# Last head pair of a gated cross-attention block: VectorE normalises two softmax units earlier, GpSimd's last output-weight rest waits for the softmax, and the feed-forward rows are transposed through four banks

## The chip, the core and the metric

The kernel runs on one core of one Trainium2 chip. Its time is device microseconds (us) of the execution. PE is TensorE, DVE is VectorE, ACT is ScalarE, POOL is GpSimd, SP is the engine whose queue issues the DMAs.

## What is computed

The reference, cut to what matters here:

```python
def attention(h, ctx, mask, bias, ln_weight, w_q, w_k, w_v, w_out):   # 8 x 128 rows of 512, 32 heads of 128
    q, k, v = (rmsnorm(h) * ln_weight) @ w_q.T, ctx @ w_k.T, ctx @ w_v.T   # split into heads
    score = where(mask, q @ k.T + bias, -inf)
    return h + where(mask, softmax(score), 0) @ v @ w_out.T

def ffn(y, base_W, gate_W, lora_A, lora_B):               # 28 experts, rank 8, two experts per row
    top_vals, top_idx = top_k(y @ gate_W.T, 2)
    gates = zeros(28).at[top_idx].add(softmax(top_vals))
    return y @ base_W.T + einsum(gates * 2 * (y @ lora_A.T), lora_B)

x = x + tanh(g_xattn) * attention(layernorm(x), ...)
x = x + tanh(g_ffn)   * ffn(layernorm(x), ...)
```

## The kernel before

Each float32 factor is split into a part "hi", written by ScalarE as a rounded copy, and a rest "lo", written by VectorE or GpSimd as the difference (`rest`, `rest_at`, `rest_xf`), and each product is three matmuls (hi hi, hi lo, lo hi). The 32 heads are worked on as 16 pairs; pair `a` has four units `u` of 512 columns (two heads, two halves of the batch). Every engine has its own program, written out by hand in order, and semaphores that count finished steps set what waits for what. So the order of calls in the VectorE program is the order in which VectorE works.

The change is in the last pair, `LAST` = 15, where the steady loop has ended:

- **TensorE**, in this order: the values of pair 14 (`values`, four times `pv`), then `open_out(0)`, `turn(15, 0)`, `open_out(1)`, `pv(15, 0)`, `turn(15, 1)`, `open_out(2)`, `pv(15, 1)`, `turn(15, 2)`, `open_out(3)`, `pv(15, 2)`, `turn(15, 3)`, `last_out(0)`, `last_out(1)`, `pv(15, 3)`, `last_out(2)`, `last_out(3)`, `open_out(4)` to `open_out(7)`, and `last_out(4)` to `last_out(7)` with `turn_xf(0)` to `turn_xf(3)` between them, then `logits(0)` to `logits(3)` and the feed-forward products. `open_out(b)` is pair 14's share of output tile `b` and needs pair 14's rests (`at_split`); `turn(15, u)` transposes the softmax of unit `u` into the bank `turn_ps` and needs VectorE's `normalise(15, u)` (`probs_done`); `pv(15, u)` needs VectorE's copy of it, `copy_turned(15, u)`; `last_out(b)` for b below 4 needs pair 15's rests of units 0 and 1. `open_out(1)` also takes the bank of pair 14's unit 2, and so waits for `rest_at(14, 2)`.
- **VectorE**: `add_bias(15, u)` (two instructions: score plus bias, and a maximum over rows), `normalise(15, u)` (a reciprocal L1401, a small product L1403 and a 512-column product L1406, all from SBUF), `copy_turned` (L1418), `rest_at(14, u)` and `last_rest(u)` (L1424, one input in PSUM), `residual(i)` (L1501, a scalar_tensor_tensor with both tensors in SBUF), `last_out(i)` and `statistics(i)` (L1508, L1513), and for the feed-forward `rest_xf(i)` (L1169).
- **GpSimd**: four weight rests, then `rest(WO, LAST)` (L571, 1024 columns, SBUF to SBUF), the rest of pair 15's output weights, as soon as ScalarE has written the hi part. `last_out` on TensorE waits for it, and so does SP's reload of that slot, behind which SP issues the loads of x tiles 4 to 7.
- **The feed-forward rows**: ScalarE normalises row tile `i` (`norm_xf`, L1086), TensorE transposes it (`turn_xf`, L2048), ScalarE writes the hi part out of the bank (`lead_xf`, L1091) and VectorE the rest (`rest_xf`). The tiles alternate between the banks `score_ps[0]` and `score_ps[1]`, so `turn_xf(2)` waits for `rest_xf(0)`. `logits` writes to `turn_ps` (tiles 0 and 1) and `pv_ps` (2 and 3).

Of the kernel before, what the change touches and what calls it, by code (L numbers as in the profile page):

```python
# [16 lines left out]
F32 = mybir.dt.float32  # L17
# [3 lines left out]
ALU = mybir.AluOpType  # L21
# [3 lines left out]
P = 128  # L25
B, S, D = 8, 128, 512
# [21 lines left out]
G = B // 2  # L48
# [16 lines left out]
def build(nc, x, ctx_t, weights, v_weights, bias, mask, g_x, g_f, ln_w, out):  # L65
    ctx = ExitStack()
    with ctx:
        def sb(name, shape, dt=F32):
            return ctx.enter_context(nc.sbuf_tensor(name, shape, dt))

        def sem(name):
            return ctx.enter_context(nc.semaphore(name))

        def bank(name):
            return ctx.enter_context(nc.psum_tensor(name, [P, 512], F32))


        xt_hi, xt_lo = sb("xt_hi", [P, C, T], F32R), sb("xt_lo", [P, C, T], F32R)
# [17 lines left out]
        ident = sb("ident", [P, P])  # L96
# [16 lines left out]
        score_ps = [bank(f"score_ps{i}") for i in range(2)]  # L113
# [85 lines left out]
        xf = v_sb[:, :, :].rearrange("p (i n) d -> p i (n d)", n=2)  # L199
# [79 lines left out]
        acc_done = sem("acc_done")  # L279
        mask_done, comb_done, tanh_done = sem("mask_done"), sem("comb_done"), sem("tanh_done")  # L280
# [10 lines left out]
        xf_done, xf_turned, xf_hi_done, xf_lo_done = sem("xf_done"), sem("xf_turned"), sem("xf_hi_done"), sem("xf_lo_done")  # L291
# [266 lines left out]
        def _(pool):  # L558
# [8 lines left out]
            def rest(k, p, hi=None, lo=None):  # L567

                hi, lo = (w_hi[:, k, :], w_lo[:, k, :]) if hi is None else (hi, lo)
                pool.wait_ge(w_hi_done[k], p + 1)  # L570
                pool.tensor_tensor(lo, w_raw[:, k, :], hi.bitcast(F32), ALU.subtract).then_inc(w_lo_done[k], 1)  # L571
# [177 lines left out]
            for k in (WV, WK, WQ):  # L749
                rest(k, 1)  # L750
            rest(WO, LAST - 1)
            rest(WO, LAST, *wo_last)
            for g in range(2):
                inverse_root(3 + g, slice(g * G, (g + 1) * G), 1)
# [4 lines left out]
        def _(act):  # L759
# [328 lines left out]

            def lead_xf(i):
                act.wait_ge(xf_turned, i + 1)  # L1090
                act.activation(xt_hi[:, :, i * P:(i + 1) * P], score_ps[i % 2][:, :].rearrange("p (c s) -> p c s", c=C),  # L1091
                               ACT.Copy).then_inc(xf_hi_done, 1)

            def exp_gap(g):
# [30 lines left out]
        def _(dve):  # L1125
# [41 lines left out]
            def rest_xt(i, hi_done, lo_done, banks):  # L1167
                dve.wait_ge(hi_done, i + 1)
                dve.tensor_tensor(xt_lo[:, :, i * P:(i + 1) * P], banks[i % len(banks)][:, :].rearrange("p (c s) -> p c s", c=C),  # L1169
                                  xt_hi[:, :, i * P:(i + 1) * P].bitcast(F32), ALU.subtract).then_inc(lo_done, 1)  # L1170
# [213 lines left out]
            def add_bias(a, u):  # L1384

                j, t = u % HP, u // HP
                dve.wait_ge(scores_done, a * UNITS + (u + 1))
                if isinstance(a, int) and a == 0:

                    dve.wait_ge(q_stored[u // 2, u % 2], 16 * NQ)  # L1390
                dve.wait_ge(comb_done, a * HP + (j + 1))
                dve.tensor_tensor(probs[:, u, :, :], score_banks[u][:, :].rearrange("p (b s) -> p b s", b=BU),
                                  comb[:, j, t * BU:(t + 1) * BU, :], ALU.add).then_inc(biased, 1)
                dve.wait_ge(biased, a * UNITS + (u + 1))
                dve.tensor_reduce(neg_max[:, u, :], probs[:, u, :, :], AX.X, ALU.max, negate=True).then_inc(max_done, 1)  # L1395

            def normalise(a, u):

                t = u // HP
                dve.wait_ge(exp_done, a * UNITS + (u + 1))  # L1400
                dve.reciprocal(row_scale[:, u, :], row_sum[:, u, :]).then_inc(scaled, 1)  # L1401
                dve.wait_ge(scaled, a * (2 * UNITS) + (2 * u + 1))
                dve.tensor_tensor(row_scale[:, u, :], row_scale[:, u, :], row_any[:, t * BU:(t + 1) * BU],  # L1403
                                  ALU.mult).then_inc(scaled, 1)
                dve.wait_ge(scaled, a * (2 * UNITS) + (2 * u + 2))
                dve.tensor_tensor(probs[:, u, :, :], probs[:, u, :, :],  # L1406
                                  row_scale[:, u, :].unsqueeze(2).to_broadcast([P, BU, S]), ALU.mult).then_inc(probs_done, 1)
# [7 lines left out]
            def copy_turned(a, u):  # L1415

                dve.wait_ge(turned, u + 1)
                dve.tensor_copy(probs_t[:, u // HP, :, (u % HP) * BU:(u % HP + 1) * BU, :].rearrange("p a b q -> p b a q"),  # L1418
                                turn_ps[:, :].rearrange("p (b a q) -> p b a q", b=BU, a=NB)).then_inc(turn_copied, 1)

            def rest_at(a, u, hi=at_hi, lo=at_lo):
                dve.wait_ge(at_hi_done, a * UNITS + (u + 1))
                to = (slice(0, P), u % HP, half(u // HP))
                dve.tensor_tensor(lo[to], pv_bank(a, u)[:, :], hi[to].bitcast(F32), ALU.subtract).then_inc(at_split, 1)  # L1424
# [61 lines left out]
            add_bias(LAST, 0)  # L1486
            add_bias(LAST, 1)
            add_bias(LAST, 2)
            rest_at(LAST - 1, 0)
            rest_at(LAST - 1, 1)  # L1490
            add_bias(LAST, 3)


            dve.wait_ge(tanh_done, 1)

            dve.wait_ge(acc_done, B * LAST)

            def residual(i):

                dve.wait_ge(x2_in[i], 16)  # L1500
                dve.scalar_tensor_tensor(out=acc[:, i, :], in0=acc[:, i, :], scalar=tanh_g[:, 0:1], in1=x_again[i],  # L1501
                                         op0=ALU.mult, op1=ALU.add).then_inc(resid_done, 1)
# [67 lines left out]
            def last_rest(u):  # L1570
                rest_at(LAST, u, *at_last)
# [3 lines left out]
                return statistics(i)  # L1575

            def rest_xf(i):
                rest_xt(i, xf_hi_done, xf_lo_done, score_ps)

            normalise(LAST, 0)  # L1580
            rest_at(LAST - 1, 2)
            rest_at(LAST - 1, 3)
            normalise(LAST, 1)
            copy_turned(LAST, 0)
            normalise(LAST, 2)
            normalise(LAST, 3)
# [49 lines left out]
        def _(pe):  # L1636
            def split_product(o, lhs, rhs, terms, each=None, start=True, stop=True):


                for n in range(terms):  # L1640
                    if each:
                        each(n)
                    for m, (l, r) in enumerate(((0, 0), (1, 0), (0, 1))):
                        mm = pe.matmul(o, lhs(l, n), rhs(r, n), start=(start and n == 0 and m == 0),  # L1644
                                       stop=(stop and n == terms - 1 and m == 2))
                return mm
# [125 lines left out]
            for t in range(2):  # L1772
                wait = k_pieces(t)
                for c in range(C):
                    wait(c)
                    for j in range(HP):
                        o = proj_ps[t * HP + j][:, :]
                        at = slice(c * HP * DH + j * DH, c * HP * DH + (j + 1) * DH)
                        for n, (l, r) in enumerate(((0, 0), (1, 0), (0, 1))):
                            mm = pe.matmul(o, w2[l][:, WK, at], ct2[r][:, c, half(t)], start=(c == 0 and n == 0), stop=(c == C - 1 and n == 2))  # L1780
# [260 lines left out]
            def turn_xf(i):  # L2041

                pe.wait_ge(xf_done, i + 1)
                if i >= 2:

                    pe.wait_ge(xf_lo_done, i - 1)
                for c in range(C):
                    mm = pe.transpose(score_ps[i % 2][:, c * P:(c + 1) * P], xf[:, i % G, c * P:(c + 1) * P], ident[:, :])  # L2048
                mm.then_inc(xf_turned, 1)

            def rows(i):
# [2 lines left out]
            def logits(i):  # L2054

                pe.wait_ge(xf_lo_done, i + 1)
                if i >= G:

                    pe.wait_ge(hg_done, G)
                else:  # L2060

                    pe.wait_ge(at_split, NPH * UNITS)
                split_product(lg_ps(i), rows(i), lambda s, c: lg_w[s][:, c, :], C).then_inc(logits_done, 1)

            def base(i):
# [120 lines left out]
```

## Time and profile before

| what | value |
|---|---|
| time, median of 3 runs | 841.45 us (840.96 to 841.49) |
| the profiled execution's own time | 840.79 us |
| its span, first to last instruction | 839.0 us |
| granted TensorE clock, mean of the span | 0.991 of full speed |
| busy: PE, DVE, ACT, POOL | 819.3, 589.7, 380.1, 429.6 us |

Rows of the trace give the start and the length in us from the span's start. A figure in brackets at the end of a row is how long the engine sat idle before it, and whose work ended that wait. Matmuls are pipelined: the next one starts before the modelled end of the one ahead, so the step from one start to the next is what one costs.

### The profile page before, as it was taken

Reading aid. Unit: us, or ns where it says so; the run is one execution under the profiler, and the core shown is the slowest. Engines: PE = TensorE matmul, PEld = TensorE weight load, DVE = VectorE, ACT = ScalarE, POOL = GpSimd, SP = SyncE. Lnnn points to the kernel's source line nnn. Section 1 sums busy time; section 2 is a strip of 40 time slices with the busy share of each in tenths; the row PEclk is TensorE's granted clock in tenths of the full one; section 3 lists DMA queues with packets and bytes.
Section 4 is the critical chain, followed back from the end, with each engine's and each line's share of the span. In section 5 each row is a group of like instructions: output and inputs, shape, how many; then the busy total and the mean of one; then the engine's idle time right before and its main releaser. Section 6 shows DMA issues by size and latency. Waiting matters only on the chain.

```text
span 839.0 us, 14328 instructions
## 1 busy us (share of the span) xinstructions
PE 819.3 (98%) x4270; PEld 703.2 (84%) x4270; DVE 589.7 (70%) x1009; ACT 380.1 (45%) x1042; POOL 429.6 (51%) x402
## 2 busy tenths in 40 slices
PE   8999999999999999879999999999999999998998
PEld 7888888878888899768888888888888888887886
DVE  6985556667635346567788778877887778779852
ACT  5564444456142434364455535553456344642410
POOL 1376656670658265257744675457545764471200
PEclk9999999999999999969999999999999999999999
DMA  8246455453453545855565556555665456644002
GB/s 312 90 147 241 159 178 176 163 174 115 150 195 141 169 174 145 265 205 172 182 237 195 175 176 228 207 182 170 209 225 183 155 206 225 217 144 147 1 26 75
DMA packets 78556, 145.48 MB, mean 173 GB/s; under 512 B 7872, under 2 KB 44736, under 8 KB 76608
## 3 DMA queue, kind: packets, MB, share of 16 engines
q1 hardware_dynamic: 78528, 145.12, 51.3%
q8 instruction: 15, 0.25, 0.1%
q14 instruction: 13, 0.11, 0.0%
HBM read 94.77 MB, written 50.33 MB: 173 GB/s over the span
## 4 chain that ended last, share of the span: by engine, by line
PE 88%; DVE 3%; DMA 3%; issue 2%; ACT 2%; SPq 1%; POOL 1%; DVEq 0%; ACTq 0%; POOLq 0%
PE proj_ps L1836 17%; PE proj_ps L1644 13%; PE proj_ps L1892 12%; PE proj_ps L1911 8%; PE score_ps L1644 7%; PE score_ps L1911 5%; PE proj_ps L1712 4%; PE score_ps L1681 3%; PE proj_ps L2077 3%; PE pv_ps L1911 2%; PE turn_ps L1911 2%; PE turn_ps L1892 2%; PE pv_ps L1892 2%; PE score_ps L1712 2%; PE turn_ps L1681 2%
## 5 line engine op out<-in xcount | busy, mean ns | idle before, releaser
L582 POOL TENSOR_TENSOR comb<-mask_add,bias_sb 128x1024 f32<-128x1024 f32 x32 | 77.3, 2437 | 163.6 <-DVE attn L1406 163.6
L784 ACT ACTIVATE attn<-attn,neg_max 128x128 f32<-128x128 f32 x256 | 99.2, 391 | 35.0 <-DVE neg_max L1395 35.0
L990 ACT ACTIVATE w_hi<-w_raw 128x256 fp32r<-128x256 f32 x105 | 39.8, 413 | 103.1 <-POOL w_raw L656 70.3
L1428 DVE TENSOR_TENSOR acc<-proj_ps,acc 128x512 f32<-128x512 f32 x70 | 48.3, 690 | 37.0 <-PE proj_ps L1644 37.0
L666 POOL TENSOR_TENSOR w_lo<-w_raw,w_hi 128x256 fp32r<-128x256 f32 x105 | 73.3, 738 | 0.0
L1644 PE MATMUL proj_ps<-w_hi,tf_hi 128*128 128x512 f32 x156 | 61.1, 391 | 0.4 <-DVE tf_lo L1424 0.4
L1644 PE MATMUL proj_ps<-w_lo,tf_hi 128*128 128x512 f32 x156 | 60.7, 389 | 0.0
L1644 PE MATMUL proj_ps<-w_hi,tf_lo 128*128 128x512 f32 x156 | 60.7, 389 | 0.0
L618 POOL TENSOR_TENSOR w_lo<-w_raw,w_hi 128x256 fp32r<-128x256 f32 x60 | 46.0, 772 | 24.2 <-ACT w_hi L853 24.1
L1275 DVE TENSOR_TENSOR w_lo<-w_raw,w_hi 128x1024 fp32r<-128x1024 f32 (+1 forms) x21 | 27.9, 1345 | 38.0 <-ACT w_hi L890 38.0
L571 POOL TENSOR_TENSOR w_lo<-w_raw,w_hi 128x1024 fp32r<-128x1024 f32 x20 | 47.7, 2388 | 8.0 <-ACT w_hi L764 8.0
L1245 DVE TENSOR_TENSOR w_lo<-w_raw,w_hi 128x256 fp32r<-128x256 f32 x45 | 32.9, 732 | 26.7 <-ACT w_hi L848 26.2
L1712 PE MATMUL proj_ps<-attn,v_sb 128*128 128x128 f32 x376 | 46.5, 282 | 5.1 <-DMA attn<-block_spill 3.6
L1712 PEld LDWEIGHTS proj_ps<-attn,v_sb 128*128 128x128 f32 x376 | 44.9, 198 | 5.4 <-DMA attn<-block_spill 3.8
L1424 DVE TENSOR_TENSOR tf_lo<-proj_ps,tf_hi 128x512 fp32r<-128x512 f32 x47 | 32.0, 691 | 23.8 <-ACT tf_hi L790 21.9
L784 ACT ACTIVATION_READ_ACCUMULATOR attn<-attn,neg_max 128x1 f32 x256 | 48.7, 190 | 0.0
L890 ACT ACTIVATE w_hi<-w_raw 128x1024 fp32r<-128x1024 f32 (+1 forms) x27 | 26.4, 1002 | 43.9 <-POOL w_raw L702 21.3
L1406 DVE TENSOR_TENSOR attn<-attn,row_scale 128x512 f32<-128x512 f32 x64 | 44.3, 692 | 2.2
L1395 DVE TENSOR_REDUCE neg_max<-attn 128x4 f32<-128x512 f32 x64 | 43.9, 686 | 2.2
L853 ACT ACTIVATE w_hi<-w_raw 128x256 fp32r<-128x256 f32 x60 | 24.9, 417 | 42.3 <-PE proj_ps L1836 38.1
L693 POOL TENSOR_TENSOR w_lo<-w_raw,w_hi 128x1024 fp32r<-128x1024 f32 (+1 forms) x6 | 13.3, 2220 | 57.9 <-ACT w_hi L890 56.8
L1892 PE MATMUL proj_ps<-ct_hi,w_hi 128*128 128x512 f32 x90 | 36.8, 409 | 3.2 <-DVE tf_lo L1424 3.2
(334 smaller groups left out, 2530.8 us busy)
## 6 DMA issues: line engine op xcount, KB each, us to landing
w_raw<-in_weights SPq DMA_DIRECT2D x52, 512.0 KB, 5.5
v_sb<-v_spill SPq DMA_DIRECT2D x32, 512.0 KB, 3.7
q_spill<-attn SPq DMA_DIRECT2D x60, 256.0 KB, 3.0
qt<-q_spill SPq DMA_DIRECT2D x15, 1024.0 KB, 4.8
block_spill<-block_sb SPq DMA_DIRECT2D x30, 512.0 KB, 3.5
attn<-block_spill SPq DMA_DIRECT2D x120, 128.0 KB, 2.9
w_raw<-in_v_weights SPq DMA_DIRECT2D x12, 512.0 KB, 4.2
v_spill<-v_sb SPq DMA_DIRECT2D x12, 512.0 KB, 4.8
```

What stands on the lines that cost most here:

```text
L571: pool.tensor_tensor(lo, w_raw[:, k, :], hi.bitcast(F32), ALU.subtract).then_inc(w_lo_done[k], 1)
L582: pool.tensor_tensor(comb[:, j, :, :], mask_add[:, :, :], bias_sb[:, j:j + 1, :].to_broadcast([P, B, S]), ALU.add).then_inc(comb_done, 1)
L618: pool.tensor_tensor(columns(w_lo, WO, n), columns(w_raw, s_raw(i), n), columns(w_hi, WO, n).bitcast(F32), ALU.subtract).then_inc(qs_lo, 1)
L666: pool.tensor_tensor(columns(w_lo, slot, n), raw, columns(w_hi, slot, n).bitcast(F32), ALU.subtract).then_inc(k_lo, 1)
L784: e = act.activation(probs[:, u, i, :], probs[:, u, i, :], ACT.Exp, bias=neg_max[:, u, i:i + 1], accum_out=row_sum[:, u, i:i + 1])
L1406: dve.tensor_tensor(probs[:, u, :, :], probs[:, u, :, :], row_scale[:, u, :].unsqueeze(2).to_broadcast([P, BU, S]), ALU.mult).then_inc(pro ...
L1428: dve.tensor_tensor(acc[:, b, :], out_banks[b][:, :], acc[:, b, :], ALU.add).then_inc(acc_done, 1)
L1644: mm = pe.matmul(o, lhs(l, n), rhs(r, n), start=(start and n == 0 and m == 0), stop=(stop and n == terms - 1 and m == 2))
L1712: mm = pe.matmul(pv_bank(a, u)[:, i * S:(i + 1) * S], v_sb[:, b, j * DH:(j + 1) * DH], probs_t[:, t, :, j * BU + i, :], start=True, stop=True)
L1836: mm = pe.matmul(o[:, :], w[l][:, c, :], x[r][:, c, :], start=(start and c == 0 and m == 0), stop=(c == 1 and m == 2), skip_group_check=no ...
L1892: mm = pe.matmul(o[:, :], w[l][:, c, :], x[r][:, c, :], start=(start and c == 0 and m == 0), stop=(c == 1 and m == 2), skip_group_check=no ...
L1911: mm = pe.matmul(banks[m][:, 0:VN[g]], x[l][:, c, m * P:(m + 1) * P], w, start=(start and c == 0 and n == 0), stop=(c == 1 and n == 2), sk ...
```

## The change

It has four parts. VectorE runs `normalise(15, 0)` ahead of pair 14's rests 0 and 1, and `normalise(15, 1)` and `copy_turned(15, 0)` ahead of rests 2 and 3. The calls behind them change places too: `copy_turned(15, 1)` now stands between the normalisations of units 2 and 3, and `residual(0)` behind `copy_turned(15, 2)`. GpSimd starts `rest(WO, LAST)` only when all four units of pair 15 are normalised. The first four row tiles of the feed-forward are transposed into four banks, `score_ps[0]`, `score_ps[1]`, `turn_ps` and `pv_ps`, so `turn_xf(2)` and `turn_xf(3)` wait for pair 15's rests only, and `logits` of tiles 0 and 1 wait for `rest_xf(2)`, those of 2 and 3 for `rest_xf(3)`, since they write to these banks. No work is added or taken away.

```diff
+        def xf_ps(i):
+            return xn_ps[i] if i < G else score_ps[i % 2]
...
             rest(WO, LAST - 1)
+            pool.wait_ge(probs_done, NPH * UNITS)
             rest(WO, LAST, *wo_last)
...
             add_bias(LAST, 2)
+            normalise(LAST, 0)
             rest_at(LAST - 1, 0)
             rest_at(LAST - 1, 1)
             add_bias(LAST, 3)
-            dve.wait_ge(tanh_done, 1)
-            dve.wait_ge(acc_done, B * LAST)
+            normalise(LAST, 1)
...
-            normalise(LAST, 0)
+            dve.wait_ge(tanh_done, 1)
+            dve.wait_ge(acc_done, B * LAST)
+            copy_turned(LAST, 0)
             rest_at(LAST - 1, 2)
             rest_at(LAST - 1, 3)
-            normalise(LAST, 1)
-            copy_turned(LAST, 0)
             normalise(LAST, 2)
+            copy_turned(LAST, 1)
             normalise(LAST, 3)
-            copy_turned(LAST, 1)
-            residual(0)
             last_rest(0)
             copy_turned(LAST, 2)
+            residual(0)
             residual(1)
             last_rest(1)
...
             def turn_xf(i):
                 pe.wait_ge(xf_done, i + 1)
-                if i >= 2:
+                if i >= G:
                     pe.wait_ge(xf_lo_done, i - 1)
+                elif i >= 2:
+                    pe.wait_ge(at_split, NPH * UNITS)
                 for c in range(C):
-                    mm = pe.transpose(score_ps[i % 2][:, c * P:(c + 1) * P], ...)
+                    mm = pe.transpose(xf_ps(i)[:, c * P:(c + 1) * P], ...)
...
             def logits(i):
                 pe.wait_ge(xf_lo_done, i + 1)
...
-                    pe.wait_ge(at_split, NPH * UNITS)
+                    pe.wait_ge(xf_lo_done, i // 2 + 3)
```

VectorE's row from the third maximum of the last pair on, before (`tf_lo` are pair 14's rests, L1401 to L1406 a normalisation):

```order
L1395 TENSOR_REDUCE neg_max<-attn 128x4 [waits biased]
L1424 TENSOR_TENSOR tf_lo<-proj_ps3,tf_hi 128x512 [waits at_hi_done]
L1424 TENSOR_TENSOR tf_lo<-proj_ps0,tf_hi 128x512 [waits at_hi_done]
L1392 TENSOR_TENSOR attn<-score_ps1,comb 128x512 [waits comb_done,scores_done]
L1395 TENSOR_REDUCE neg_max<-attn 128x4 [waits biased]
L1401 RECIPROCAL row_scale<-row_sum 128x4 [waits exp_done,acc_done,tanh_done]
L1403 TENSOR_TENSOR row_scale<-row_scale,row_any 128x4 [waits scaled]
L1406 TENSOR_TENSOR attn<-attn,row_scale 128x512 [waits scaled]
L1424 TENSOR_TENSOR tf_lo<-proj_ps1,tf_hi 128x512 [waits at_hi_done]
```

The same place in the changed kernel, from just behind that maximum (its line numbers are 5 higher):

```order
L1406 RECIPROCAL row_scale<-row_sum 128x4 [waits exp_done]
L1408 TENSOR_TENSOR row_scale<-row_scale,row_any 128x4 [waits scaled]
L1411 TENSOR_TENSOR attn<-attn,row_scale 128x512 [waits scaled]
L1429 TENSOR_TENSOR tf_lo<-proj_ps3,tf_hi 128x512 [waits at_hi_done]
L1429 TENSOR_TENSOR tf_lo<-proj_ps0,tf_hi 128x512 [waits at_hi_done]
L1397 TENSOR_TENSOR attn<-score_ps1,comb 128x512 [waits comb_done,scores_done]
L1400 TENSOR_REDUCE neg_max<-attn 128x4 [waits biased]
L1406 RECIPROCAL row_scale<-row_sum 128x4 [waits exp_done]
L1408 TENSOR_TENSOR row_scale<-row_scale,row_any 128x4 [waits scaled]
L1411 TENSOR_TENSOR attn<-attn,row_scale 128x512 [waits scaled]
L1423 COPY attn<-turn_ps 128x4x4x32 [waits turned,acc_done,tanh_done]
L1429 TENSOR_TENSOR tf_lo<-proj_ps1,tf_hi 128x512 [waits at_hi_done]
```

The first normalisation has moved ahead of two rests, and the rest out of `proj_ps1`, for which `open_out(1)` waits, now stands behind the second normalisation and a copy.

VectorE's row from the last normalisation's large product on, before (`ct_lo` are pair 15's rests, L1501 the residuals):

```order
L1406 TENSOR_TENSOR attn<-attn,row_scale 128x512 [waits scaled]
L1418 COPY attn<-turn_ps 128x4x4x32 [waits turned]
L1501 SCALAR_TENSOR_TENSOR acc<-acc,tanh_g,mask_add 128x512 [waits x2_in0]
L1424 TENSOR_TENSOR ct_lo<-pv_ps,ct_hi 128x512 [waits at_hi_done]
L1418 COPY attn<-turn_ps 128x4x4x32 [waits turned]
L1501 SCALAR_TENSOR_TENSOR acc<-acc,tanh_g,mask_add 128x512 [waits x2_in1]
L1424 TENSOR_TENSOR ct_lo<-score_ps0,ct_hi 128x512 [waits at_hi_done]
```

And in the changed kernel:

```order
L1411 TENSOR_TENSOR attn<-attn,row_scale 128x512 [waits scaled]
L1429 TENSOR_TENSOR ct_lo<-pv_ps,ct_hi 128x512 [waits at_hi_done]
L1423 COPY attn<-turn_ps 128x4x4x32 [waits turned]
L1504 SCALAR_TENSOR_TENSOR acc<-acc,tanh_g,mask_add 128x512 [waits x2_in0]
L1504 SCALAR_TENSOR_TENSOR acc<-acc,tanh_g,mask_add 128x512 [waits x2_in1]
L1429 TENSOR_TENSOR ct_lo<-score_ps0,ct_hi 128x512 [waits at_hi_done]
```

Two residuals now stand together ahead of pair 15's rest of unit 1, and the copy of unit 1 has left this place.

TensorE's row around the third and fourth transposed row tile (L2048), before:

```order
L1644 MATMUL proj_ps1<-ct_lo,ct_hi 128x512
L2048 MATMUL score_ps0<-ident,v_sb 128x128 [waits xf_lo_done,xf_done]
L2048 MATMUL score_ps0<-ident,v_sb 128x128 x3
L2048 MATMUL score_ps1<-ident,v_sb 128x128 [waits xf_lo_done,xf_done]
L2048 MATMUL score_ps1<-ident,v_sb 128x128 x3
L1644 MATMUL proj_ps2<-ct_hi 128x512 [waits w_lo_done2,at_split,w_lo_done1,w_lo_done0]
```

And in the changed kernel:

```order
L1649 MATMUL proj_ps1<-ct_lo,ct_hi 128x512
L2055 MATMUL turn_ps<-ident,v_sb 128x128 [waits at_split,xf_done]
L2055 MATMUL turn_ps<-ident,v_sb 128x128 x3
L2055 MATMUL pv_ps<-ident,v_sb 128x128 [waits at_split,xf_done]
L2055 MATMUL pv_ps<-ident,v_sb 128x128 x3
L1649 MATMUL proj_ps2<-ct_hi 128x512 [waits w_lo_done2,at_split,w_lo_done1,w_lo_done0]
```

Nothing changes place here; the banks are others, and the wait for VectorE's feed-forward rests has gone from both tiles.

## Rows read from the trace of the kernel before

**Rows 1.** Chain that ended last, from 783 us: start, length, what

```profile
783.75 1.22 PE score_ps L2048 x8
...
798.94 0.87 PE score_ps L2048 x8
...
835.73 0.75 DVE attn L1567
```

**Rows 2.** Timeline of PE, last pair: start, length, line, operation [idle before, releaser]

```profile
753.57 0.47 PE L1644 MATMUL proj_ps<-w_hi,tf_hi 128*128 128x512 f32 x1 [0.37 <-DVE tf_lo L1424]
...
755.80 0.66 PE L1689 MATMUL turn_ps<-ident,attn 128*128 128x128 f32 x4 [0.63 <-DVE attn L1406]
756.40 0.50 PE L1644 MATMUL proj_ps<-w_hi,tf_hi 128*128 128x512 f32 x1
...
758.61 1.16 PE L1712 MATMUL pv_ps<-attn,v_sb 128*128 128x128 f32 x8 [0.55 <-DVE attn L1418]
...
762.58 1.16 PE L1712 MATMUL score_ps<-attn,v_sb 128*128 128x128 f32 x8 [0.98 <-DVE attn L1418]
...
763.93 0.47 PE L1644 MATMUL proj_ps<-w_hi,tf_hi 128*128 128x512 f32 x1
...
765.39 1.05 PE L1712 MATMUL score_ps<-attn,v_sb 128*128 128x128 f32 x8
766.28 0.60 PE L1689 MATMUL turn_ps<-ident,attn 128*128 128x128 f32 x4
766.64 0.48 PE L1644 MATMUL proj_ps<-ct_hi 128*128 128x512 f32 x1
```

**Rows 3.** Timeline of DVE, last pair and first feed-forward step

```profile
752.13 1.29 DVE L1424 TENSOR_TENSOR tf_lo<-proj_ps,tf_hi 128x512 fp32r<-128x512 f32 x2 [1.10 <-ACT tf_hi L790]
...
754.65 0.17 DVE L1401 RECIPROCAL row_scale<-row_sum 128x4 f32<-128x4 f32 x1
...
755.66 1.28 DVE L1424 TENSOR_TENSOR tf_lo<-proj_ps,tf_hi 128x512 fp32r<-128x512 f32 x2
...
757.87 0.68 DVE L1418 COPY attn<-turn_ps 128x512 f32<-128x512 f32 x1
...
758.67 1.51 DVE L1403 TENSOR_TENSOR row_scale<-row_scale,row_any 128x4 f32<-128x4 f32 x1
...
764.21 0.69 DVE L1418 COPY attn<-turn_ps 128x512 f32<-128x512 f32 x1 [0.43 <-PE turn_ps L1689]
...
777.02 0.75 DVE L1501 SCALAR_TENSOR_TENSOR acc<-acc,tanh_g,w_raw 128x512 f32<-128x512 f32 x1
...
785.50 1.27 DVE L1169 TENSOR_TENSOR xt_lo<-score_ps,xt_hi 128x512 fp32r<-128x512 f32 x2
```

**Rows 4.** Timeline of POOL, the output-weight rest and the two small powers

```profile
757.64 2.52 POOL L571 TENSOR_TENSOR ct_lo<-w_raw,ct_hi 128x1024 fp32r<-128x1024 f32 x1 [8.05 <-ACT ct_hi L764]
777.19 1.45 POOL L588 TENSOR_TENSOR root<-root_of,pow_half 128x4 f32<-128x4 f32 x1 [17.03 <-DVE root_of L1146]
...
790.69 1.02 POOL L588 TENSOR_TENSOR root<-root_of,pow_half 128x4 f32<-128x4 f32 x1 [1.65 <-DVE root_of L1146]
```

**Rows 5.** Timeline of PE around the transposed feed-forward rows

```profile
782.68 0.40 PE L1644 MATMUL proj_ps<-ct_lo,ct_hi 128*128 128x512 f32 x1
783.75 1.22 PE L2048 MATMUL score_ps<-ident,v_sb 128*128 128x128 f32 x8 [0.67 <-DVE xt_lo L1169]
784.73 0.47 PE L1644 MATMUL proj_ps<-ct_hi 128*128 128x512 f32 x1
```

**Rows 6.** Timeline of PE at its two longest waits inside the kernel

```profile
352.00 2.02 PE L1712 MATMUL proj_ps<-attn,v_sb 128*128 128x128 f32 x16 [1.53 <-DMA v_sb<-v_spill]
357.59 3.79 PE L1712 MATMUL proj_ps<-attn,v_sb 128*128 128x128 f32 x16 [3.56 <-DMA attn<-block_spill]
```

**Rows 7.** Stretches: busy us and instructions of PE, PEld, DVE, ACT, POOL; clock, DMA, GB/s

```profile
351.00:354.00 3.00, 2.00 (x16) 1.86 (x16) 0.00 (x0) 0.00 (x0) 0.00 (x0) 1.00 0.40 143
...
366.00:369.00 3.00, 3.00 (x8) 2.31 (x7) 2.90 (x6) 1.99 (x11) 3.00 (x3) 0.50 0.29 115
```

More of the change, by code:

```diff
@@ L1090, in lead_xf @@
                 act.wait_ge(xf_turned, i + 1)
-                act.activation(xt_hi[:, :, i * P:(i + 1) * P], score_ps[i % 2][:, :].rearrange("p (c s) -> p c s", c=C),
+                act.activation(xt_hi[:, :, i * P:(i + 1) * P], xf_ps(i)[:, :].rearrange("p (c s) -> p c s", c=C),
                                ACT.Copy).then_inc(xf_hi_done, 1)
@@ L1577, in rest_xf @@
             def rest_xf(i):
-                rest_xt(i, xf_hi_done, xf_lo_done, score_ps)
-            normalise(LAST, 0)
+                dve.wait_ge(xf_hi_done, i + 1)
+                dve.tensor_tensor(xt_lo[:, :, i * P:(i + 1) * P], xf_ps(i)[:, :].rearrange("p (c s) -> p c s", c=C),
+                                  xt_hi[:, :, i * P:(i + 1) * P].bitcast(F32), ALU.subtract).then_inc(xf_lo_done, 1)
+            dve.wait_ge(tanh_done, 1)
+            dve.wait_ge(acc_done, B * LAST)
+            copy_turned(LAST, 0)
             rest_at(LAST - 1, 2)
             rest_at(LAST - 1, 3)
-            normalise(LAST, 1)
-            copy_turned(LAST, 0)
             normalise(LAST, 2)
+            copy_turned(LAST, 1)
             normalise(LAST, 3)
-            copy_turned(LAST, 1)
-            residual(0)
             last_rest(0)
             copy_turned(LAST, 2)
+            residual(0)
             residual(1)
@@ L2043, in turn_xf @@
                 pe.wait_ge(xf_done, i + 1)
-                if i >= 2:
+                if i >= G:
                     pe.wait_ge(xf_lo_done, i - 1)
+                elif i >= 2:
+                    pe.wait_ge(at_split, NPH * UNITS)
                 for c in range(C):
-                    mm = pe.transpose(score_ps[i % 2][:, c * P:(c + 1) * P], xf[:, i % G, c * P:(c + 1) * P], ident[:, :])
+                    mm = pe.transpose(xf_ps(i)[:, c * P:(c + 1) * P], xf[:, i % G, c * P:(c + 1) * P], ident[:, :])
                 mm.then_inc(xf_turned, 1)
```

## The prediction

> **What bounds the kernel now.** I read the chain that ended last first, since it says which engine's gain can reach the end. From 783.75 us on, its pieces are TensorE alone, one behind the other, up to VectorE's last instruction at 835.73 [rows 1]. So whatever TensorE gains before the feed-forward comes off the time, if nothing that it needs there is late. Then I read TensorE's timeline ahead of that point for idle time. In the last pair it waits 0.37, 0.63, 0.55 and 0.98 us, each time for VectorE [rows 2], and once more 0.67 us for the first feed-forward rest [rows 5]. That is all that the change can win: about 3 us. Last I read VectorE's and GpSimd's timelines at the same times, to see why VectorE was late. One product of 4 columns took 1.51 us there and ended at 760.18, just as GpSimd's output-weight rest, begun at 757.64, ended (760.16) [rows 3, 4].
>
> **The part on the last pair.** I follow TensorE from 753.57, which stays: the new `normalise(15, 0)` takes 1.01 us until the next instruction starts (754.65 to 755.66) and falls into the 1.10 us in which VectorE waits for ScalarE ahead of 752.13 [rows 3]. It costs nothing, with 0.09 to spare; without that cover it would cost 1.01.
>
> The steps that I need: six matmuls of `open_out` 1.46 (763.93 to 765.39), `pv` 0.89 (765.39 to 766.28), `turn` 0.36 (766.28 to 766.64) [rows 2]. From the start of a `turn` to the copy that waits for it: `turn(15, 2)` started 0.36 ahead of 763.93, the copy at 764.21, so 0.64 [rows 2, 3]. A 512-column VectorE instruction takes 0.69 and lets the next begin after 0.6. From a normalisation's start to the transpose that it releases: 754.65 to 755.80, 1.15.
>
> - `turn(15, 0)` finds its softmax ready and starts at 753.57 + 1.46 = 755.03, before 755.80: 0.77 earlier.
> - `normalise(15, 1)` stands where `normalise(15, 0)` stood, so `copy_turned(15, 0)` starts at 755.67 (755.03 + 0.64), `rest_at(14, 2)` at 756.27 and ends at 756.96. Before, it began at 755.66 [rows 3]. `open_out(1)` waits for it, and starts at 757.02 where it started at 756.40: 0.62 later. TensorE's short waits become one of about 1.6 us.
> - From there nothing holds TensorE for a while: `pv(15, 0)` 758.48, `turn(15, 1)` 759.37, `open_out(2)` 759.73, `pv(15, 1)` 761.19 (before 762.58; its copy starts at 760.01 and ends at 760.70), `turn(15, 2)` 762.08, `open_out(3)` 762.44, `pv(15, 2)` 763.90, `turn(15, 3)` 764.79. `last_out(0)` could start at 765.15, before 766.64.
> - `last_out(0)` needs `last_rest(1)`, which now stands behind two residuals. GpSimd's rest starts when `normalise(15, 3)` ends: 760.01 + 0.60 + 1.15 = 761.76, and ends at about 764.2 to 764.3 [rows 4]. `residual(0)` is due at 762.08 + 0.64 + 0.60 = 763.32, while GpSimd works. Both its tensors lie in SBUF, as those of the blocked product did. Whether a scalar_tensor_tensor is blocked too, no row shows head on. The nearest is 777.02 [rows 3]: there one ran to 777.77, and GpSimd's small power begun beside it at 777.19 took 1.45, where the same power without it took 1.02 [rows 4]. So the two kept each other waiting, and I take `residual(0)` as held until GpSimd ends. It ends about 0.6 later (764.85; the blocked product needed almost nothing more once free), `residual(1)` at 765.5, `last_rest(1)` starts at 765.4 and ends at 766.1, `last_out(0)` starts at 766.2. Gain: 0.45. Bounds: not held, `last_rest(1)` ends at 765.32 and `last_out(0)` starts at 765.4, gain 1.25; held, with a full 0.75 of work behind GpSimd and 0.15 us to TensorE's start, gain 0.25.
>
> The Trainium skill says of this place (SBUF — State Buffer, "Who interferes with whom") that a VectorE instruction with two SBUF inputs and a GpSimd instruction that reads SBUF exclude each other for a whole instruction. By that rule GpSimd's rest, moved out of the way of the normalisations, now stands in the way of the residuals, and the total below is 1.4 us; without it, it is 2.2.
>
> The removed and moved waits for `tanh_done` and `acc_done` hang on work that was done long before. GpSimd's later end also moves SP's reload of the output-weight slot and, queued behind it, x tiles 4 to 7, by 4 us; the first of them is used at 777.02 [rows 3], some 12 us behind GpSimd's new end, so this is hidden; it would cost only if the loads took longer than that. Between `last_out(0)` and `turn_xf(0)` nothing changes its place, so TensorE and VectorE keep their distances there, all 0.45 earlier.
>
> **The part on the feed-forward rows.** In the old times: TensorE's last matmul ahead of the third row tile starts at 782.68, so the next could start 0.24 later (1.46 by six), at 782.92, but started at 783.75 [rows 5]. With its own bank, `turn_xf(2)` goes at 782.92. Eight transposes that do not wait take 0.87 [rows 1], so the next product starts at 783.79 and not at 784.73 [rows 5]: 0.94, say 0.95. The price is the later wait of `logits(0)`, which now needs `rest_xf(2)`: VectorE starts it at 785.50 and it ends by 786.2 [rows 3]. TensorE has two products to run first, 2 x 1.46, and arrives at 786.6 or 786.7. The wait costs nothing, with 0.4 us to spare; `rest_xf(3)`, for which tiles 2 and 3 wait, ends 0.6 later, and TensorE has two tiles of logits to run till then.
>
> **Sum.** 0.45 + 0.95 = 1.40 us. The profiled execution took 840.79 (span 839.0 and 1.79 around it) and would take 839.4. The median of the runs is 841.45, 0.66 more; against it I forecast 840.05. Held and not held give 1.2 to 2.2, and a lost second part 0.45.
>
> **Rivals.**
> 1. *The residuals are not held by GpSimd.* Then the first part gives 1.25 and the total is 2.2: 839.25. For it: every row of a blocked VectorE instruction that I have is a tensor_tensor. Against it: the power's extra 0.43.
> 2. *The feed-forward part is swallowed.* TensorE is 0.95 earlier but VectorE's later steps (`rest_xf(2)`, the second norm, the gates) hang on VectorE's own row and not on TensorE alone. If one has less than that to spare, a new wait behind 783 eats it: total 0.45, 841.0. Against it: the chain shows TensorE without a wait from there to the end [rows 1], and at the one new wait I count 0.4 to spare.
> 3. *The clock falls: slower.* TensorE's one idle stretch becomes 1.6 us long. After an idle stretch of 3.56 us ahead of 357.59 [rows 6] the granted clock was 0.50 still in 366 to 369 (1.2 GHz, 8 matmuls started in 3 us [rows 7]), over 8 us of matmuls at half speed. If that came here, some 8 us from 757 on would carry half their work; a waiting share of about 1 us taken off, it costs 3 us and the total is 1.6 slower: 843.05. Against it: an idle stretch of 1.53 us ahead of 352.00 [rows 6] left the clock at 1.00 in 351 to 354 [rows 7]. [...]
>
> The Trainium skill (TensorE: Matmul & The Clock Gate, "What's actually happening") has the same mechanism: an idle engine is put back to the lower of its two clocks and gets the full one back only by being busy. By that rule rival 3 could come at 757; the trace agrees at 357.59 and shows that it did not come at 352.00.
>
> **Chances.** Forecast, residuals held: 0.62. Rival 1: 0.20. Rival 2: 0.12. Rival 3: 0.06. What a measurement of this kernel can tell from no change is about 0.2%, 1.7 us, so 839.8 or less counts as faster. Rival 1 lies there; the forecast's 840.05 lies 0.3 short of it, and I give a third of its chance to the other side. So faster 0.40, the same 0.55 (the rest of the forecast, and rival 2), slower 0.05. The range goes from rival 1 to rival 2, with 0.35 more on each side for the spread of the runs shown (0.53): 838.9 to 841.35.
>
> **What would show each step.** In the profile of the changed kernel: TensorE's `turn(15, 0)` directly behind `open_out(0)`, one wait of about 1.6 us ahead of `open_out(1)` released by VectorE's rest, no waits ahead of `pv(15, 0)` and `pv(15, 1)`; no 4-column product of more than 0.2 us; GpSimd's rest from about 761.8 to 764.2; a `residual(0)` of about 1.5 us that ends 0.6 behind GpSimd, and a wait of 1 us ahead of `last_out(0)` (of 0.25, and a residual of 0.75, by rival 1); no wait ahead of `turn_xf(2)` and none ahead of `logits(0)`; the clock at 1.00 throughout. I am wrong if `rest_at(14, 0)` no longer starts at 752.13, if `open_out(1)` starts much behind 757.0, or if a wait stands between 787 us and the end.

## The result, and the profile after

| | median | lowest to highest | runs |
|---|---|---|---|
| before | 841.37 us | 840.14 to 842.60 | 16 |
| after | 839.86 us | 838.27 to 841.44 | 16 |

The ratio is 0.9984, with a 95% interval from 0.9977 to 0.9992: 1.3 us less, between 0.7 and 1.9 (the medians differ by 1.51). The interval excludes no change, but the gain is smaller than the 0.2%, 1.7 us, from which on the prediction wanted to call the kernel faster. The forecast was 840.05.

The two profiled executions must not be compared by their spans. That of after took 841.44 (span 839.6), longer than that of before, because it lost 2 us long before the changed place. This is TensorE's timeline of after at its two long waits in the middle, the rows that answer to [rows 6]:

```profile
354.11 2.02 PE L1717 MATMUL proj_ps<-attn,v_sb 128*128 128x128 f32 x16 [1.56 <-DMA v_sb<-v_spill]
359.88 3.78 PE L1717 MATMUL proj_ps<-attn,v_sb 128*128 128x128 f32 x16 [3.75 <-DMA attn<-block_spill]
```

They stand 2.11 and 2.29 us later than before, and no instruction that the change touches runs until 400 us later. In the ten profiled executions of this study `open_out(0)`, the first of TensorE's steps in the last pair, starts between 752.39 and 756.03 us, though TensorE's program is the same in all up to there. So below I measure every kernel from that start. The **tail** is the time from the start of `open_out(0)` to the end of VectorE's last instruction. Before it is 753.57 to 836.48 [rows 1, 2], which is 82.91 us. It falls into two pieces at the start of `last_out(0)`: 13.07 and 69.84.

TensorE's timeline of after in the last pair, against [rows 2]:

```profile
755.62 0.47 PE L1649 MATMUL proj_ps<-w_hi,tf_hi 128*128 128x512 f32 x1 [0.37 <-DVE tf_lo L1429]
...
757.09 0.60 PE L1694 MATMUL turn_ps<-ident,attn 128*128 128x128 f32 x4
759.16 0.50 PE L1649 MATMUL proj_ps<-w_hi,tf_hi 128*128 128x512 f32 x1 [1.48 <-DVE tf_lo L1429]
...
760.66 1.05 PE L1717 MATMUL pv_ps<-attn,v_sb 128*128 128x128 f32 x8
...
763.37 1.05 PE L1717 MATMUL score_ps<-attn,v_sb 128*128 128x128 f32 x8
...
766.97 0.60 PE L1694 MATMUL turn_ps<-ident,attn 128*128 128x128 f32 x4
768.31 0.47 PE L1649 MATMUL proj_ps<-ct_hi 128*128 128x512 f32 x1 [0.74 <-DVE ct_lo L1429]
```

The short waits ahead of `turn(15, 0)` (757.09), `pv(15, 0)` (760.66) and `pv(15, 1)` (763.37) have gone. In their place stand one long one of 1.48 us ahead of `open_out(1)` (759.16), the lump of the text below, and one of 0.74 ahead of `last_out(0)` (768.31). `last_out(0)` starts 12.69 us behind `open_out(0)`: the first piece is 0.38 shorter.

VectorE's timeline of after, against [rows 3], with the feed-forward rests and the last instruction:

```profile
753.00 0.17 DVE L1406 RECIPROCAL row_scale<-row_sum 128x4 f32<-128x4 f32 x1
...
754.19 1.29 DVE L1429 TENSOR_TENSOR tf_lo<-proj_ps,tf_hi 128x512 fp32r<-128x512 f32 x2
...
757.82 0.69 DVE L1423 COPY attn<-turn_ps 128x512 f32<-128x512 f32 x1
758.43 1.28 DVE L1429 TENSOR_TENSOR tf_lo<-proj_ps,tf_hi 128x512 fp32r<-128x512 f32 x2
...
759.83 0.16 DVE L1408 TENSOR_TENSOR row_scale<-row_scale,row_any 128x4 f32<-128x4 f32 x1
...
762.18 0.69 DVE L1423 COPY attn<-turn_ps 128x512 f32<-128x512 f32 x1 [1.47 <-PE turn_ps L1694]
...
765.50 2.06 DVE L1504 SCALAR_TENSOR_TENSOR acc<-acc,tanh_g,mask_add 128x512 f32<-128x512 f32 x2
767.49 0.68 DVE L1429 TENSOR_TENSOR ct_lo<-score_ps,ct_hi 128x512 fp32r<-128x512 f32 x1
...
778.70 0.74 DVE L1504 SCALAR_TENSOR_TENSOR acc<-acc,tanh_g,w_raw 128x512 f32<-128x512 f32 x1
...
787.18 0.67 DVE L1582 TENSOR_TENSOR xt_lo<-turn_ps,xt_hi 128x512 fp32r<-128x512 f32 x1
...
836.38 0.75 DVE L1570 SCALAR_TENSOR_TENSOR attn<-proj_ps,tanh_g,acc 128x512 f32<-128x512 f32 x1 [0.61 <-PE proj_ps L2102]
```

`normalise(15, 0)` (753.00) lies ahead of pair 14's rests (754.19), and these start 1.43 us ahead of `open_out(0)`, as before (1.44). That alone would not show a delay common to both. But the rests wait for ScalarE's hi part, in the chain before and after:

```profile
751.62 0.49 ACT tf_hi L790
```

```profile
753.67 0.49 ACT tf_hi L795
```

The first rest starts 0.51 us behind that piece before (752.13, [rows 3]) and 0.52 after, so the normalisation ahead of it has not moved it, nor the start from which the tail is counted.

The small product that had taken 1.51 us takes 0.16 (759.83). VectorE then idles 1.47 ahead of the copy of unit 1 (762.18): TensorE's lump is handed on to it. But the two residuals, printed as one row, take 2.06 (765.50), and pair 15's rest of unit 1 stands behind them (767.49). GpSimd's timeline of after, against [rows 4], shows the reason:

```profile
763.96 2.39 POOL L575 TENSOR_TENSOR ct_lo<-w_raw,ct_hi 128x1024 fp32r<-128x1024 f32 x1 [12.31 <-DVE attn L1411]
```

The output-weight rest runs from 763.96 to 766.35, so it covers the start of the first residual. GpSimd's later end did no harm by SP's reload: the row that answers to 777.02 is 778.70, 23.08 us behind `open_out(0)` (23.45 before), with no wait.

TensorE's timeline of after around the transposed rows, against [rows 5]:

```profile
782.01 1.36 PE L2055 MATMUL score_ps<-ident,v_sb 128*128 128x128 f32 x8 [0.23 <-ACT v_sb L1091]
...
784.59 0.60 PE L2055 MATMUL turn_ps<-ident,v_sb 128*128 128x128 f32 x4
785.02 0.60 PE L2055 MATMUL pv_ps<-ident,v_sb 128*128 128x128 f32 x4
785.38 0.47 PE L1649 MATMUL proj_ps<-ct_hi 128*128 128x512 f32 x1
...
788.21 0.28 PE L1649 MATMUL turn_ps<-w_hi,xt_hi 128*128 128x256 f32 x1
```

Tiles 0 and 1 wait 0.23 for ScalarE (782.01), as they did before. Tiles 2 and 3 (784.59, 785.02) follow their product without a wait, and `logits(0)` (788.21) does not wait either: `rest_xf(2)`, the VectorE row 787.18 above, ended at 787.85. From `last_out(0)` at 768.31 to the product behind the tiles at 785.38 it takes 17.07 us; before it took 18.09 (766.64 to 784.73, [rows 2, 5]). That is the other 1.02.

The chain that ended last, of after, against [rows 1], from the transposed tiles on:

```profile
783.37 1.38 PE proj_ps L1649 x6
784.75 0.44 PE turn_ps L2055 x4
...
833.60 2.76 PE proj_ps L2102 x12
...
836.38 0.75 DVE attn L1570
```

From 783.37 it is TensorE alone up to VectorE's last row, as before; the piece of VectorE's `rest_xf` ahead of tile 2 (0.70 us at 782.91 before) is no longer in it. Two stretches of after (busy time and count of PE, PEld, DVE, ACT and POOL; then the granted clock, the DMA share and GB/s):

```profile
753.50:768.30 14.80, 12.23 (x80) 10.53 (x80) 12.56 (x24) 7.92 (x26) 2.39 (x1) 1.00 0.55 186
768.30:788.20 19.90, 19.61 (x96) 16.06 (x97) 17.59 (x34) 6.53 (x10) 2.31 (x2) 1.00 0.19 66
```

The clock stays at 1.00 in and behind the pair (in 788.20 to 839.60 too), so through the wait of 1.48 us. The tail is 755.62 to 837.13, 81.51: 1.40 less than before, the sum of the forecast.

### The profile page after: what moved, and what is told of

It reads as the page before. It is cut to its first block, busy times and chain, and to the rows that moved or that the text cites. A ratio compares the mean times of both kernels' runs of the same rounds, so it can differ in the third digit from the quotient of the medians.

```text
span 839.6 us, 14329 instructions
## 1 busy us (share of the span) xinstructions
PE 820.9 (98%) x4270; PEld 706.1 (84%) x4270; DVE 588.7 (70%) x1009; ACT 380.1 (45%) x1042; POOL 429.1 (51%) x402
## 4 chain that ended last, share of the span: by engine, by line
PE 92%; DVE 3%; DMA 2%; ACT 1%; issue 1%; SPq 0%; POOL 0%; DVEq 0%; ACTq 0%
PE proj_ps L1841 17%; PE proj_ps L1649 15%; PE proj_ps L1897 12%; PE proj_ps L1916 8%; PE score_ps L1649 7%; PE score_ps L1916 5%; PE proj_ps L1717 4%; PE score_ps L1686 3%; PE proj_ps L2084 3%; PE pv_ps L1916 2%; PE turn_ps L1916 2%; PE turn_ps L1897 2%; PE pv_ps L1897 2%; PE proj_ps L1785 2%; PE turn_ps L1686 2%; PE pv_ps L1686 1%
```

## The experiments

My theory: the time comes from two independent places, 0.4 in the last pair and 1.0 at the feed-forward rows, and the first is small because GpSimd's rest was only moved from one VectorE instruction on the path to another. The rivals: one place brings it all, or GpSimd's wait is what brings the first gain. Every kernel's tail, in us:

| kernel | to `last_out(0)` | from there | tail | median | ratio to before, 95% interval |
|---|---|---|---|---|---|
| before | 13.07 | 69.84 | 82.91 | | |
| after | 12.69 | 68.82 | 81.51 | 839.86 | 0.9984 [0.9977, 0.9992] |
| e1_banks_only | 13.06 | 68.86 | 81.92 | 839.77 | 0.9997 [0.9987, 1.0007] |
| e2_pair_only | 12.69 | 69.86 | 82.55 | 840.59 | 0.9999 [0.9989, 1.0008] |
| e3_no_pool_wait | 12.25 | 68.82 | 81.07 | 838.07 | 0.9975 [0.9965, 0.9985] |
| e4_residuals_later | 11.71 | 68.83 | 80.54 | 837.71 | 0.9967 [0.9954, 0.9980] |
| e5_later_no_wait | 11.91 | 68.84 | 80.75 | 838.06 | 0.9977 [0.9968, 0.9986] |
| e6_rest_first | 10.21 | 68.83 | 79.04 | 835.78 | 0.9946 [0.9932, 0.9960] |
| e7_rest_first_no_wait | 11.92 | 68.83 | 80.75 | 837.91 | 0.9973 [0.9962, 0.9983] |
| e8_wait_only | 12.61 | 69.86 | 82.47 | 839.55 | 0.9989 [0.9979, 0.9998] |

The ratios stand against the runs of the kernel before that shared the chip (median 841.37 for after, 840.00 for e1 to e4, 840.22 for e5 to e8). Each tail's difference to before lies inside its ratio's interval, but only the tails tell tenths of a microsecond apart. Each tail is read from one execution. Where two kernels share a piece unchanged, it repeats: 13.07 and 13.06 (before and e1), 12.69 twice (after and e2), and the piece behind within 0.04.

**One place each.** e1 is the kernel before with the four banks alone; against the kernel before:

```diff
+        def xf_ps(i):
+            return xn_ps[i] if i < G else score_ps[i % 2]
...
-                if i >= 2:
+                if i >= G:
...
+                elif i >= 2:
+                    pe.wait_ge(at_split, NPH * UNITS)
...
-                    pe.wait_ge(at_split, NPH * UNITS)
+                    pe.wait_ge(xf_lo_done, i // 2 + 3)
```

e2 is the changed kernel with the two banks of before; against the changed kernel:

```diff
-            return xn_ps[i] if i < G else score_ps[i % 2]
+            return score_ps[i % 2]
...
-                if i >= G:
+                if i >= 2:
...
-                    pe.wait_ge(xf_lo_done, i // 2 + 3)
+                    pe.wait_ge(at_split, NPH * UNITS)
```

> The kernel before with the four banks for the feed-forward rows alone. I measure the tail from the start of open_out(0) on TensorE to the end of VectorE's last instruction: 82.91 us before, 81.51 in the changed kernel. My theory, that the two parts add: the tail is 0.95 to 1.02 shorter than before (81.9 to 82.0), last_out(0) still starts 13.07 after open_out(0), no wait ahead of the third transposed row tile nor ahead of the first logits. Rival, that the first part made the room for the second: less than 0.5 shorter, with a wait ahead of the first logits.

> The changed kernel with the feed-forward rows back in two banks, so only the order in the last pair and GpSimd's wait are changed. My theory: last_out(0) starts 12.6 to 12.7 after open_out(0) (13.07 before), the tail is 0.38 to 0.45 shorter than before (82.5), and the wait of 0.67 ahead of the third row tile is back. Rival, parts not independent: anything from no gain to 1.0.

TensorE of e1, and behind it of e2:

```profile
756.03 0.47 PE L1650 MATMUL proj_ps<-w_hi,tf_hi 128*128 128x512 f32 x1 [0.37 <-DVE tf_lo L1428]
...
765.04 1.16 PE L1718 MATMUL score_ps<-attn,v_sb 128*128 128x128 f32 x8 [0.98 <-DVE attn L1422]
```

```profile
753.23 0.47 PE L1649 MATMUL proj_ps<-w_hi,tf_hi 128*128 128x512 f32 x1 [0.37 <-DVE tf_lo L1429]
...
765.92 0.47 PE L1649 MATMUL proj_ps<-ct_hi 128*128 128x512 f32 x1 [0.72 <-DVE ct_lo L1429]
...
783.03 1.22 PE L2053 MATMUL score_ps<-ident,v_sb 128*128 128x128 f32 x8 [0.67 <-DVE xt_lo L1582]
```

e1 keeps the waits of the last pair (0.98 at 765.04, as before) and wins 0.98 from `last_out(0)` on. e2 has the 0.72 ahead of `last_out(0)` and the 0.67 at the third tile, and wins 0.38 ahead of `last_out(0)`. Together the tails win 0.99 + 0.36 = 1.35, and both parts in one kernel 1.40. So the parts add, within 0.05, and each is as large as its own place says. By the run times alone neither could be told from nothing.

**GpSimd's wait.** e3 is the changed kernel without the wait:

```diff
-            pool.wait_ge(probs_done, NPH * UNITS)
             rest(WO, LAST, *wo_last)
```

> The changed kernel without GpSimd's wait for the softmax, so its output-weight rest runs early again. My theory, that the wait only moves the hold from a normalisation, where VectorE has 1.5 us of idle time, to the residuals, which stand on the path: the small product of normalise(15, 2) is held for about 2.4 us, the two residuals take 1.4 together and not 2.06, last_out(0) starts 12.2 to 12.3 after open_out(0) (12.69 in the changed kernel), the tail is 81.1. Rival, that the wait is what wins: the held normalisation makes copy_turned(15, 1) late as before, last_out(0) starts 13 or more after open_out(0), the tail is 81.8 or more.

VectorE and then GpSimd of e3:

```profile
756.82 2.27 DVE L1407 TENSOR_TENSOR row_scale<-row_scale,row_any 128x4 f32<-128x4 f32 x1
...
762.71 1.41 DVE L1503 SCALAR_TENSOR_TENSOR acc<-acc,tanh_g,mask_add 128x512 f32<-128x512 f32 x2
764.04 0.69 DVE L1428 TENSOR_TENSOR ct_lo<-score_ps,ct_hi 128x512 fp32r<-128x512 f32 x1
```

```profile
756.69 2.38 POOL L575 TENSOR_TENSOR ct_lo<-w_raw,ct_hi 128x1024 fp32r<-128x1024 f32 x1 [8.05 <-ACT ct_hi L768]
```

The rest now starts at 756.69 and holds `normalise(15, 2)`'s product of 4 columns for 2.27 us (756.82 to 759.09; GpSimd ends at 759.07). The residuals take 1.41 together, and `last_out(0)` comes 0.44 sooner than with the wait. In this order the hold of 2.27 falls for the most part into time that VectorE has, since TensorE is behind by its lump of 1.48: `pv(15, 1)` comes only 0.11 late (1.57 behind `open_out(2)`, whose six matmuls take 1.46). The one on the residuals falls onto the path. So the wait, which removes a hold that looks bad, costs 0.44 where it stands.

**The residuals behind the rest that TensorE waits for.** e4 is the changed kernel with one line moved:

```diff
             copy_turned(LAST, 2)
+            last_rest(1)
             residual(0)
             residual(1)
-            last_rest(1)
```

> The changed kernel with residual(0) and residual(1) behind last_rest(1). My theory, that GpSimd's hold on the residuals and the residuals' own time are all that last_out(0) waits for: it starts 11.6 to 11.7 after open_out(0), directly behind turn(15, 3), the hold is still there but off the path, and the tail is 80.5, 1.0 shorter than in the changed kernel. Rival, that last_out(0) would then wait for GpSimd's rest itself, or for ScalarE's hi part: it starts at 12.3 or later and the tail is 81.2.

VectorE of e4:

```profile
762.52 0.69 DVE L1423 COPY attn<-turn_ps 128x512 f32<-128x512 f32 x1 [0.42 <-PE turn_ps L1694]
763.12 0.68 DVE L1429 TENSOR_TENSOR ct_lo<-score_ps,ct_hi 128x512 fp32r<-128x512 f32 x1
763.72 1.46 DVE L1504 SCALAR_TENSOR_TENSOR acc<-acc,tanh_g,mask_add 128x512 f32<-128x512 f32 x2
```

`last_out(0)` starts at 11.71, directly behind `turn(15, 3)`: 0.98 sooner than in the changed kernel. GpSimd's rest ran there from 761.57 to 763.97. Copy and rest (762.52, 763.12), which have at most one input in SBUF, ran beside it at their usual 0.69 and 0.68, and the residuals began 0.25 ahead of its end and took 1.46 for 1.41.

**The wait and the order together.** e6 is e4 with pair 14's rest of unit 2, for which `open_out(1)` waits, ahead of `normalise(15, 1)`:

```diff
             add_bias(LAST, 3)
+            rest_at(LAST - 1, 2)
             normalise(LAST, 1)
...
             copy_turned(LAST, 0)
-            rest_at(LAST - 1, 2)
             rest_at(LAST - 1, 3)
```

e5 is e4, and e7 is e6, without GpSimd's wait, the same line as in e3. e8 is the kernel before with that wait and nothing else:

```diff
             rest(WO, LAST - 1)
+            pool.wait_ge(probs_done, NPH * UNITS)
             rest(WO, LAST, *wo_last)
```

> The kernel with last_rest(1) ahead of residual(0) and residual(1), and GpSimd's rest of weights not held behind the softmax. Theory (a held VectorE instruction costs what is queued behind it): the rest now starts as soon as GpSimd is free, and normalise(15,2)'s small product is held by it, so that copy(1) and pv(1) come about 0.3 late; last_out(0) starts about 12.0 us after open_out(0) where it is 11.71 with the wait, and the tail (from the start of open_out(0) to VectorE's end) is about 80.85, 0.3 longer than the 80.54 with the wait. Rival (the wait buys nothing once the residuals stand later): tail 80.5 or less.

> The kernel with last_rest(1) ahead of the residuals, and besides pair 14's rest of unit 2 ahead of normalise(15,1) on VectorE. Theory (the lump ahead of open_out(1) is idle time that later work does not give back): open_out(1) starts about 1.83 us after open_out(0) (3.54 in the changed kernel), pv(0) waits about 0.15, last_out(0) starts at about 10.2, GpSimd's rest lies from about 6.9 to 9.3, and the tail is about 79.05: 1.5 shorter than with the residuals later alone, 3.9 shorter than before, a ratio of about 0.9954. Rival: the 1.5 comes back as a wait for VectorE's copies or for GpSimd's rest, and the tail is 80 or more.

> The same with GpSimd's rest of weights not held behind the softmax. Theory (what the wait is worth is set by what stands behind the held instruction): normalise(15,2) is held to about 6.5 us after open_out(0), copy(1) comes at about 7.1 to 7.8 and pv(1) at about 7.85 instead of 6.25; the tail is about 80.6, 1.6 longer than with the wait. Rival (the wait is worth nothing here either, as GpSimd's start is merely moved): tail about 79.0.

> The kernel before, with nothing but GpSimd's rest of weights held behind the softmax. Theory: normalise(15,2)'s small product is no longer held and pv(1) starts earlier, but residual(0), which stands ahead of last_rest(0) on VectorE, is held by the later rest to about 9.4 us after open_out(0); copy(2) comes late and pv(2) waits about 0.7; last_out(0) starts at about 12.6 (13.07 before), and the tail is about 82.5 (82.91 before). Rival A: the wait by itself brings over 1 us, tail 81.9 or less. Rival B: it brings nothing, tail 82.9.

TensorE of e6, and of e7:

```profile
753.53 0.47 PE L1649 MATMUL proj_ps<-w_hi,tf_hi 128*128 128x512 f32 x1 [0.37 <-DVE tf_lo L1429]
...
755.36 0.50 PE L1649 MATMUL proj_ps<-w_hi,tf_hi 128*128 128x512 f32 x1
...
756.96 1.16 PE L1717 MATMUL pv_ps<-attn,v_sb 128*128 128x128 f32 x8
...
763.74 0.47 PE L1649 MATMUL proj_ps<-ct_hi 128*128 128x512 f32 x1
```

```profile
753.00 0.47 PE L1648 MATMUL proj_ps<-w_hi,tf_hi 128*128 128x512 f32 x1 [0.37 <-DVE tf_lo L1428]
...
760.86 1.16 PE L1716 MATMUL score_ps<-attn,v_sb 128*128 128x128 f32 x8 [1.45 <-DVE attn L1422]
...
764.92 0.47 PE L1648 MATMUL proj_ps<-ct_hi 128*128 128x512 f32 x1
```

In e6 no wait is printed in the pair behind `open_out(0)` any more: `open_out(1)` follows at 755.36, 1.83 behind `open_out(0)`, and `last_out(0)` at 10.21. `pv(15, 0)` still comes 0.14 late (756.96, 1.60 behind `open_out(1)`), 0.15 in the forecast. In e7 the same order leaves a wait of 1.45 ahead of `pv(15, 1)` (760.86), since VectorE's product is held by GpSimd:

```profile
757.10 2.38 DVE L1407 TENSOR_TENSOR row_scale<-row_scale,row_any 128x4 f32<-128x4 f32 x1
```

```profile
757.08 2.39 POOL L575 TENSOR_TENSOR ct_lo<-w_raw,ct_hi 128x1024 fp32r<-128x1024 f32 x1 [8.06 <-ACT ct_hi L768]
```

The held product ends at 759.48, GpSimd at 759.47. In e8 the moved rest holds `residual(0)` instead, which in that order stands ahead of pair 15's rest of unit 0:

```profile
760.31 2.49 DVE L1502 SCALAR_TENSOR_TENSOR acc<-acc,tanh_g,mask_add 128x512 f32<-128x512 f32 x1
```

```profile
759.87 2.38 POOL L571 TENSOR_TENSOR ct_lo<-w_raw,ct_hi 128x1024 fp32r<-128x1024 f32 x1 [11.06 <-DVE attn L1407]
```

```profile
764.05 1.16 PE L1713 MATMUL score_ps<-attn,v_sb 128*128 128x128 f32 x8 [0.52 <-DVE attn L1419]
```

The wait ahead of `pv(15, 1)` has gone with GpSimd's hold on the product, but one of 0.52 has come ahead of `pv(15, 2)` (764.05). The forecast's 0.7 is counted from start to start, and so it is 0.70: `open_out(3)` starts at 761.89 and its six matmuls take 1.46. All four tails lie within 0.15 of what was expected. What GpSimd's wait is worth, from pairs of kernels that differ in it alone:

| VectorE's order | without the wait | with it | the wait brings |
|---|---|---|---|
| before | 82.91 | 82.47 | 0.44 |
| changed | 81.07 | 81.51 | -0.44 |
| residuals later | 80.75 | 80.54 | 0.21 |
| residuals later, rest of unit 2 first | 80.75 | 79.04 | 1.71 |

The last two rows also say that moving the rest of unit 2 is worth 1.50 with the wait and nothing without it. The two edits are one: the first makes TensorE early, the second keeps VectorE from being late for it.

e6 beats both kernels: 0.9946 of before, 0.9932 to 0.9960, its tail 3.87 shorter than before and 2.47 shorter than after.

## Why the prediction came out right, and where single steps missed

- **The bound.** What TensorE gained ahead of `last_out(0)` and at the tiles reached the end whole, as read. The time from `last_out(0)` to the end is 68.82 to 68.86 in all kernels with four banks and 69.84 to 69.86 in those with two, whatever happened ahead of it. One step missed: the printed waits were added up to "about 3 us" as all that the change can win, and e6 wins 3.87. A printed wait is counted from the modelled end of the matmul ahead and leaves out part of what the wait costs. From start to start in [rows 2], `open_out(1)` to `pv(15, 0)` is 2.21 us (756.40 to 758.61) where six matmuls take 1.46: 0.75 for a printed 0.55.
- **`normalise(15, 0)` costs nothing.** Right: the first of pair 14's rests starts 0.52 behind ScalarE's piece of the chain, 0.51 before.
- **`open_out(1)` late, in one lump.** Right in kind. The forecast's "about 1.6" runs from start to start (755.03 + 0.36 to 757.02, which is 1.63); by that count the lump is 1.71 (757.09 + 0.36 to 759.16), of which 1.48 is printed. `open_out(1)` starts 3.54 behind `open_out(0)` where I had 3.45, as the copy came 0.73 behind its `turn` (757.09 to 757.82) and not 0.64. This 0.09 goes on through the rest of the pair.
- **`last_out(0)`, gain 0.45.** Measured 0.38. The mechanism is the one forecast: GpSimd's rest from 8.34 to 10.73 behind `open_out(0)` (8.19 to about 10.65 forecast; 0.09 of the later start is the copy's, and the later end makes up the 0.07), and a residual that ends about 0.55 behind it (e8: 762.80 against 762.25). The wait ahead of `last_out(0)`, forecast as 1 us, is 0.98 from start to start (766.97 + 0.36 to 768.31), and e4, without it, is 0.98 shorter.
- **The tiles in four banks, gain 0.95.** Measured 1.02: the eight transposes took 0.79 (784.59 to 785.38), not 0.87. `rest_xf(2)` had 0.36 to spare ahead of `logits(0)`, 0.4 forecast.
- **Rival 1**, residuals not held: refuted by the 2.06 for two in the changed kernel against 1.41 in e3, and by 2.49 for one in e8. The Trainium skill (SBUF — State Buffer, "Who interferes with whom") has the rule that the prediction took: two inputs in SBUF contend with a GpSimd instruction that reads SBUF. The trace agrees, for a scalar_tensor_tensor too. The same section of the Trainium skill also says that an instruction with at most one SBUF input, outside the modes that use both ports, does not contend; the copy and the rest of e4 beside GpSimd (0.69, 0.68) agree.
- **Rival 2**, the second part swallowed: refuted by e1, 0.98 alone.
- **Rival 3**, the clock: refuted, 1.00 in all stretches of after behind 753.5. The wait of 1.48 is not longer than the 1.53 that had left the clock alone in [rows 6, 7]. The rival's price was not that of one idle stretch, though. The two of [rows 6] are not the longest waits: one of 3.22 us stands between 357.59 and the stretch at 0.50 in [rows 7].

```profile
364.59 0.79 PE L1892 MATMUL proj_ps<-ct_hi,w_hi 128*128 128x512 f32 x1 [3.22 <-DVE tf_lo L1424]
```


The two misses in size, 0.07 less and 0.07 more, cancel in the sum. That the median's difference (1.51) came within 0.11 of the tail's is partly luck: the runs of before and of after spread over 2.5 and 3.2 us.

What I did not see beforehand is how much the change left lying: its order and its wait work against each other at the residuals, and e6 shows 2.47 us more from two calls moved.

What stays open is why executions differ by up to 3.6 us ahead of the last pair. Between before and after the rows show it at 354 us, where TensorE waits for DMA; the second of the two waits there lasts 3.51 to 5.50 us over the ten executions. No run here was made to find the cause.

## What to carry to other kernels

When a long GpSimd instruction is made to start later, look for the next VectorE instruction with two SBUF inputs under its new place, and ask whether TensorE waits for what is queued behind that one; the same wait brought 1.71, 0.44, 0.21 and cost 0.44 in four orders of the same calls. Put the rest that the next product needs ahead of work that the product after it needs, and the work that nobody waits for (here the residuals) behind both. Where executions scatter by more than the change is worth, measure from a common point just ahead of it in the trace to the end: that told 0.1 us where the medians could not tell 1.

## What the runs showed of the hardware

- How long a held VectorE instruction goes on after GpSimd ends differed with the instruction: 0.01 to 0.02 us for a product of 4 columns (e7 759.48 against 759.47, e3 759.09 against 759.07), 0.55 for a 512-column scalar_tensor_tensor (e8), which takes 0.74 alone. So a tiny product can last as long as a whole GpSimd instruction, 2.38 us, and a large one little longer, 2.49.
- The start of `open_out(0)` scatters by 3.64 us over the ten profiled executions, while the 69 us from `last_out(0)` to the end repeat within 0.04 in kernels with the same banks.
